# Cross-attention over 154 context rows and a mixture of experts on one core: context rows split 127 + 27 instead of 77 + 77, the 27 spread over four groups of the TensorE array

## The chip, the cores and the metric

The kernel runs on one core of a Trainium2 chip. The metric is the time of one execution on the device in microseconds (us). The kernel before takes 612.07 us, the median of three runs (611.69 to 616.27).

## The reference

All tensors are float32. There are B = 2 samples of S = 1024 tokens of width D = 256. Two layers follow each other. The first is three rounds of slot attention in which the 1024 tokens are the slots and 154 context rows per sample are the keys and values:

```
k = LN(ctx) @ wk + bk ; v = LN(ctx) @ wv + bv          # 154 rows per sample
slots = q_mu + exp(q_logsig) * LN(x)                   # 1024 rows per sample
for 3 rounds:
    q      = LN(slots) @ wq + bq
    logits = k @ q.T * 16                              # 154 x 1024
    attn   = softmax(logits, over the 1024 slots) + 1e-8
    attn   = attn / sum(attn, over the 154 context rows)
    slots  = (attn.T @ v) @ wu + bu + slots
    slots  = gelu(LN(slots) @ w1 + b1) @ w2 + b2 + slots
    slots  = LN(slots + cond)
x = x + slots
```

The second layer is a mixture of 32 experts (8 chosen per token) and two shared ones, added to x.

## The kernel before

One core runs five instruction streams, each written out by hand in order and tied by semaphores: `sync_program` (loads), `gpsimd_program` (POOL), `vector_program` (DVE), `scalar_program` (ACT) and `tensor_program` (PE). The order of the calls at the end of each program is the order of its engine, and an instruction that waits holds up all that stand behind it. A helper such as `logits` exists on several engines under the same name.

Tokens lie in four blocks of 512 (i = 0..3; blocks 0 and 1 are sample b = 0, 2 and 3 are sample 1; q = i % 2). A round r is done per block, and blocks and rounds are interleaved. The steps of one block and round are: `square` on ACT, `from_squares` on POOL and `normalise` on ACT make the normalised tile `hat`; `transpose_slots` on PE and `evacuate` on ACT make `hatT`; `logits` on PE multiplies the context (already projected through wk and wq, tile `kq`) with `hatT`; `maxima` and `exponent_bias` on DVE make the softmax bias, `exponent` on ACT the exponentials (with their row sums), `scale_values` on DVE multiplies the values by the inverse row sums; `attend` on PE multiplies exponentials and values in two halves of two 128-token tiles, and `attend` on DVE divides and adds to the slots. Then come a second normalisation, `hidden` (PE), `gelu` (ACT), `project_back` (PE), `residual`, `slot_moments` and `norm_slots` (DVE). Maximum, bias and scaling need both blocks of a sample, so there are six such steps (b, r).

The 154 context rows of a sample are two halves h of NH = 77 rows. `logits` (L1656) makes for each half a product of 128 x 512 per 128 of the width: four products per block, in PSUM banks `banks_of(i)[h]`:

```python
for h in range(2):
    j = 2 * b + h
    for dc in range(DC):
        mm = te.matmul(bank(banks_of(i)[h]), kq[:, dc, j * NH:j * NH + P], hatT[b][:, dc, span_of(i)], ...)
    mm.then_inc(first_mm[i], 1)
```

`attend` (L1671) adds for each token tile the two halves: per call two tiles by two halves, four products of 128 x 257 (the last column is the denominator). The small constant 1e-8 enters as one more row of values, row `EPS_ROW` = 96 of `vscaled`, made once by `eps_rows` (PE, L1860) and `copy_eps_rows` (DVE, L1083).

Before round 0 the set-up makes on PE `project_values`, `project_keys`, `value_rows(0..3)` (L1829, one per half j of each sample), `project_queries` (all L1634), `key_bias` (L1840, products with one column), `hidden_bias` (L1851). After the attention rounds, block by block, the router (`choose`, `rank`, `find_places`) and POOL's `dispatch` (L609, one indirect DMA per instruction) spread the tokens to the experts, and from about 327 us a loop over 159 tiles of expert work (L1880 to L2045) runs to the end. `dispatch` of blocks 0 and 1 runs while sample 1 is in its last round; the POOL steps of that round, `from_squares(2, 5)` and `from_squares(3, 5)`, stand in POOL's queue behind `dispatch(0, 13)` and `dispatch(0, 14)`.

Of the kernel before, what the change touches and what calls it, by code (L numbers as in the profile page):

```python
# [7 lines left out]
ALU = mybir.AluOpType  # L8
# [20 lines left out]
EPS_ROW = 96  # L29
# [67 lines left out]
def build(nc, x, ctx_in, rows_in, bias_in, cols_in, mats_in, gate_wT, experts, out, xrows, yrows):  # L97
    with ExitStack() as stack:
# [46 lines left out]
        kT, vT, kq_raw = (place(arena, J * D + (1 + i) * DC * J * NH, DC, J * NH) for i in range(3))  # L145
        tail = EARLY * WCOL
        attn = [place(arena, tail + b * 2 * S, 2, S) for b in range(B)]

        KQ_WIDE = J * NH + P - NH
        kq = place(arena, tail + 4 * S, DC, KQ_WIDE)  # L150
        at = tail + 4 * S + DC * KQ_WIDE
        values = place(arena[0:NH, :], at, J, VW)
# [3 lines left out]
        qk_bias = sb("qk_bias", [NH, J])  # L156
        b1g = sb("b1g", [P, DC])
        gel = [part(hat[:, i * TQ:(i + 1) * TQ, :], 0, DC, BANK) for i in range(NB)]
        eps_ones = sb("eps_ones", [NH, P])
# [11 lines left out]
        rowmax = sb("rowmax", [NH, J, Q])  # L171
        shifted = sb("shifted", [NH, J])
        expbias = sb("expbias", [NH, J])
        rowsum = sb("rowsum", [NH, J, Q])
        rowtotal = sb("rowtotal", [NH, J])
        rrow = sb("rrow", [NH, J])
        rden = sb("rden", [P, B * T])
        gwT = sb("gwT", [P, DC, E])
# [92 lines left out]
        ctx_moments, ctx_rstd, ctx_normed = sem("ctx_moments"), sem("ctx_rstd"), sem("ctx_normed")  # L271
# [3 lines left out]
        qk_sum, qk_ready = sem("qk_sum"), sem("qk_ready")  # L275
        w1g_ready, b1_sum, b1g_ready = sem("w1g_ready"), sem("b1_sum"), sem("b1g_ready")
# [13 lines left out]
        bias_ready = per_pair("bias")  # L290
        exp_done = per_pair("exp")
# [35 lines left out]
        def banks_of(i):  # L327
            b, q = divmod(i, Q)
            return 4 * b + q, 4 * b + 2 + q

# [42 lines left out]
        SETUP_END = -(-(J * D + 4 * DC * J * NH) // WCOL)  # L373
# [137 lines left out]
        def gpsimd_program():  # L511
# [8 lines left out]
            gp.memset(kq[:, :, J * NH:], 0.0).then_inc(pool_setup, 1)  # L520
            for b in range(B):
                gp.memset(vscaled[b][:, :, :], 0.0).then_inc(pool_setup, 1)
                gp.memset(attn[b][:, 0, :], 1.0).then_inc(pool_setup, 1)
# [5 lines left out]
            def context_rstd():  # L529
                gp.wait_ge(ctx_moments, 1)  # L530
# [189 lines left out]
        def vector_program():  # L720
# [5 lines left out]
            seq.add()  # L726
            for b in range(B):
                ve.memset(attn[b][:, 1, :], 1.0).then_inc(dve_setup, 1)
# [39 lines left out]
            def maxima(i, r):  # L768
                b, q = divmod(i, Q)
                for h in range(2):  # L770
# [857 lines left out]
        def tensor_program():  # L1628
# [193 lines left out]
            def value_rows(j):  # L1822
# [3 lines left out]
                if j >= 2:  # L1826
                    te.wait_ge(values_ready, j - 1)
# [292 lines left out]
```

## Time and profile before

| | us |
|---|---|
| median of three runs | 612.07 |
| the profiled execution | 613.26 |
| its span, first to last instruction | 612.0 |
| PE busy (share of the span) | 564.6 (92%) |
| PE weight loads | 420.7 (69%) |
| DVE, ACT, POOL busy | 407.2, 372.8, 364.7 |
| share of PE in the chain that ended last | 74% |

The profiled execution lies 1.26 us over its own span and 1.19 us over the median. Each engine's busy time is the sum of its instructions. A product of PE stands as MATMUL (PE) and LDWEIGHTS (PEld); the end of a MATMUL is modelled and includes the time that the last column needs through the array, so consecutive ones overlap in the rows, and the time that one takes in a stream is the distance of starts. "128*32" is the part of the array, rows by columns. "<-" behind an idle time names what ended it.

### The profile page before, as it was taken

The numbers are of one execution on the slowest core, as the hardware profiler recorded it, in microseconds if no ns is written. First come the engines' busy times: TensorE is split into PE (matmuls) and PEld (weight loads), VectorE is DVE, ScalarE is ACT, GpSimd is POOL, SyncE is SP. The second block draws the span as 40 slices with busy tenths as digits, with TensorE's granted clock in tenths as the row PEclk, the third lists the DMA queues.
The fourth block names the chain that finished last, engine by engine and source line by source line (L and its number), as shares of the span: only waits on it lengthen the run. The fifth ranks groups of instructions, "written<-read, shape, count | busy, mean of one in ns | idle before, by whom it ended". The sixth has DMA issues, their size and how long they took to land.

```text
span 612.0 us, 11524 instructions
## 1 busy us (share of the span) xinstructions
PE 564.6 (92%) x2677; PEld 420.7 (69%) x2677; DVE 407.2 (67%) x1554; ACT 372.8 (61%) x993; POOL 364.7 (60%) x414
## 2 busy tenths in 40 slices
PE   3989889889998898697998999999999999999996
PEld 2665557564866456354666888888788888888875
DVE  7976666976868887558766444444444444688897
ACT  3767779678685655652601665566566666677660
POOL 4344133621243377886777777777777777777740
PEclk9989999999999799799799999999999999999998
DMA  8999200000000023239374999876666666999966
GB/s 283 396 396 375 110 0 2 1 1 0 2 0 2 32 81 131 94 113 346 118 243 160 318 326 333 268 228 205 205 199 211 205 202 208 324 413 411 412 245 226
DMA packets 62063, 119.69 MB, mean 196 GB/s; under 512 B 8667, under 2 KB 45583, under 8 KB 59951
## 3 DMA queue, kind: packets, MB, share of 16 engines
q1 hardware_dynamic: 48079, 77.63, 37.4%
q0 software_dynamic: 13488, 41.04, 17.8%
q8 instruction: 25, 0.41, 0.3%
q10 hardware_dynamic: 432, 0.29, 0.2%
q14 instruction: 39, 0.32, 0.2%
HBM read 61.29 MB, written 57.64 MB: 194 GB/s over the span
## 4 chain that ended last, share of the span: by engine, by line
PE 74%; DVE 8%; ACT 5%; POOL 5%; DMA 4%; issue 3%; SPq 0%; DVEq 0%; POOLq 0%; ACTq 0%
PE ps L2023 21%; PE ps L2043 11%; PE ps L1682 6%; PE ps L1656 6%; PE ps L1671 5%; PE ps L1882 5%; PE ps L1695 5%; POOL xrows L609 4%; PE ps L2036 3%; PE ps L1642 3%; PE ps L1777 2%; PE ps L1783 2%; DMA tokrow<-yrows 2%; DMA arena<-yrows 1%; DVE stat L733 1%
## 5 line engine op out<-in xcount | busy, mean ns | idle before, releaser
L2023 PE MATMUL ps<-arena,mats 128*128 x636 | 164.3, 381 | 0.7 <-issue 0.7
L609 POOL DMA_INDIRECT xrows<-tokrow,place_of x128 | 125.9, 984 | 43.0 <-issue 37.5
L1267 DVE TENSOR_TENSOR mats<-ps,mats 128x128 f32<-128x128 f32 x159 | 46.3, 291 | 104.7 <-ACT mats L1453 101.6
L2023 PEld LDWEIGHTS ps<-arena,mats 128*128 128x128 f32 x636 | 108.5, 190 | 10.0 <-issue 1.4
L2043 PE MATMUL ps<-arena,mats 128*128 x318 | 95.9, 384 | 1.0 <-DVE mats L1274 1.0
L1453 ACT ACTIVATE mats<-ps 128x128 f32<-128x128 f32 x159 | 44.2, 278 | 57.7 <-PE ps L2023 57.3
L1446 ACT COPY mats<-ps 128x256 f32<-128x256 f32 x159 | 57.9, 364 | 11.8 <-PE ps L1882 11.8
L1395 ACT ACTIVATE hat<-tokrow,shift,rstd 128x256 f32<-128x256 f32 x96 | 49.7, 590 | 13.9 <-POOL shift L540 13.9
L2043 PEld LDWEIGHTS ps<-arena,mats 128*128 128x128 f32 x318 | 48.0, 191 | 13.6 <-issue 2.0
L1387 ACT ACTIVATE hat<-tokrow,total 128x256 f32<-128x256 f32 x96 | 47.5, 499 | 15.8 <-DVE tokrow L815 10.7
L545 POOL TENSOR_SCALAR var_eps<-variance 128x4 f32<-128x4 f32 x24 | 6.3, 264 | 83.5 <-ACT hat L1387 83.2
L704 POOL DMA_INDIRECT yrows<-hatT,mats x48 | 46.3, 964 | 14.6 <-issue 11.6
L1682 PE MATMUL ps<-hatT,arena 128*128 128x512 f32 x96 | 48.9, 657 | 4.3 <-ACT hatT L1402 4.3
L1695 PE MATMUL ps<-mats,hat 128*128 128x256 f32 x192 | 44.4, 384 | 4.5 <-ACT hat L1422 4.5
L704 POOL DMA_INDIRECT yrows<-tokrow,mats x38 | 39.1, 1030 | 11.6 <-issue 7.3
L2036 PE MATMUL ps<-ident,mats 128*128 128x128 f32 x159 | 43.8, 275 | 1.7 <-DVE mats L1267 1.6
L1656 PE MATMUL ps<-hatT,arena 128*128 128x512 f32 x96 | 43.2, 596 | 2.1 <-ACT hatT L1402 2.1
L1695 PEld LDWEIGHTS ps<-mats,hat 128*128 128x128 f32 x192 | 35.6, 190 | 13.7 <-ACT hat L1422 4.8
L1671 PE MATMUL ps<-arena 128*128 128x257 f32 x192 | 44.5, 385 | 0.1
L1671 PEld LDWEIGHTS ps<-arena 128*128 128x128 f32 x192 | 36.2, 192 | 6.9 <-DVE arena L804 1.2
L1682 PEld LDWEIGHTS ps<-hatT,arena 128*128 128x128 f32 x96 | 19.9, 212 | 27.1 <-issue 21.3
L1642 PE MATMUL ps<-ident,hat 128*128 128x128 f32 x192 | 28.5, 286 | 7.9 <-ACT hat L1395 5.5
(237 smaller groups left out, 1123.6 us busy)
## 6 DMA issues: line engine op xcount, KB each, us to landing
hat<-xrows SPq DMA_DIRECT2D x81, 160.0 KB
rows<-xrows SPq DMA_DIRECT2D x78, 160.0 KB
arena<-in_experts SPq DMA_DIRECT2D x4, 1920.0 KB, 19.3
xrows<-padrow SPq DMA_DIRECT2D x32, 160.0 KB
hat<-yrows SPq DMA_DIRECT2D x5, 1024.0 KB, 9.4
tokrow<-yrows SPq DMA_DIRECT2D x5, 1024.0 KB
hatT<-yrows SPq DMA_DIRECT2D x5, 1024.0 KB
xrows<-padrow SPq DMA_DIRECT2D x1, 4960.0 KB
```

The lines of the kernel that those rows point to most:

```text
L609: gp.indirect_dma_start(out=xrows[:, :], out_offset=bass.IndirectOffsetOnAxis(ap=place_of[:, g, k:k + 1], axis=0), in_=tokrow[:, g, :], in ...
L704: gp.indirect_dma_start(out=yrows[:, :], out_offset=bass.IndirectOffsetOnAxis(ap=scatter_to[:, n:n + 1], axis=0), in_=ybuf[y_place(n)], in ...
L1387: it = ac.activation(hat[:, g, :], slots[:, g, :], ACT.Square, bias=total[:, g:g + 1], scale=-float(D), accum_out=variance[:, g:g + 1])
L1395: ac.activation(into[:, g, :], source[:, g, :], ACT.Identity, bias=shift[:, g:g + 1], scale=rstd[:, g:g + 1]).then_inc(normed[i // Q], 1)
L1446: ac.copy(turned_row[u], bank(4 + u)[:, 0:D]).then_inc(row_copied, 1)
L1656: mm = te.matmul(bank(banks_of(i)[h]), kq[:, dc, j * NH:j * NH + P], hatT[b][:, dc, span_of(i)], start=dc == 0, stop=dc == DC - 1)
L1671: mm = te.matmul(bank(banks_of(i)[k])[:, 0:D + 1], attn[b][:, h, t * P:(t + 1) * P], vscaled[b][:, h, 0:D + 1], start=h == 0, stop=h == 1)
L1682: mm = te.matmul(bank(banks_of(i)[fc]), w1g[:, dc, fc * P:(fc + 1) * P], hatT[b][:, dc, span_of(i)], start=dc == 0, stop=dc == DC - 1)
L1695: mm = te.matmul(bank(banks_of(i)[k])[:, t * D:(t + 1) * D], gel[i][:, fc, s:s + P], mat("w2", fc), start=fc == 0, stop=fc == DC - 1)
L2023: mm = te.matmul(bank(6 + u)[:, 0:2 * I], turned_row[u][:, dc * P:(dc + 1) * P], arena[:, dc * D:(E - 1) * WCOL + (dc + 1) * D][:, bass.ds ...
L2036: te.transpose(bank(u)[:, 0:I], act[u], ident[:, :]).then_inc(act_turned, 1)
L2043: te.matmul(bank(2 + u)[:, 0:D], actT[u], arena[:, 2 * D:(E - 1) * WCOL + 3 * D][:, bass.ds(at, D)], start=True, stop=True).then_inc(down_ ...
```

## The change

Per sample the context rows become MAIN = 127 and LEFT = 27, with a row of `EPS` values as row 128 of the main part. The main part's products stay as they were for one half. The 27 rows use 32 of the array's columns or rows. In `logits` the four 128-token tiles of a block go to four column groups, giving a 128 x 128 result instead of 128 x 512; in `attend` the four tiles lie in four row groups. The maximum and the sum of a left row then lie spread over four groups of partitions, so new steps collect and spread them: `turn_peaks`, `spread_tops` and `sum_left` (PE), `top_left` and `left_bias` (DVE). `exponent_left` (ACT) is new, and `same_rows` (DVE) makes the 0/1 matrix `alike` once. `value_rows`, `key_bias` and `eps_rows` follow the new split.

```diff
 def logits(i, r):                                              # PE
-    for h in range(2):
-        j = 2 * b + h
-        for dc in range(DC):
-            mm = te.matmul(bank(banks_of(i)[h]), kq[:, dc, j * NH:j * NH + P],
-                           hatT[b][:, dc, span_of(i)], start=dc == 0, stop=dc == DC - 1)
-        mm.then_inc(first_mm[i], 1)
+    for dc in range(DC):
+        mm = te.matmul(bank(banks_of(i)[0]), kq[:, dc, b * N_CTX:b * N_CTX + P], hatT[b][:, dc, span_of(i)], ...)
+    mm.then_inc(first_mm[i], 1)
+    for dc in range(DC):
+        for t in range(TQ):
+            mm = te.matmul(bank(banks_of(i)[1])[t * LW:(t + 1) * LW, 0:P], kq_left[:, dc, b * LW:(b + 1) * LW],
+                           hatT[b][:, dc, (q * TQ + t) * P:(q * TQ + t + 1) * P], ...)
+    mm.then_inc(first_mm[i], 1)
+
+def turn_peaks(b, r):                                          # PE
+    te.wait_ge(left_peaks, 2 * past_left(b, r) - 1)
+    te.transpose(spare_of(b)[0:1, P:2 * P], left_peak[:, b:b + 1], ident[:, :]).then_inc(left_spread, 1)
+
+def spread_tops(b, r):                                         # PE
+    te.wait_ge(left_peaks, 2 * past_left(b, r))
+    for t in range(LG):
+        mm = te.matmul(spare_of(b)[t * LW:(t + 1) * LW, 2 * P:2 * P + 1], left_top[0:1, b, :], ident[0:1, 0:1], ...)
+    mm.then_inc(left_spread, 1)
+
+def sum_left(b, r):                                            # PE, waits for all exponentials of (b, r)
+    ...
+    for q in range(Q):
+        mm = te.matmul(spare_of(b)[:, 2 * P + 1:2 * P + 2], alike, rowsum[:, 2 * b + 1, q:q + 1], ...)
+    mm.then_inc(left_spread, 1)

 def attend(i, r, half):                                        # PE
     for k in range(2):
         t = q * TQ + 2 * half + k
-        for h in range(2):
-            mm = te.matmul(bank(banks_of(i)[k])[:, 0:D + 1], attn[b][:, h, t * P:(t + 1) * P],
-                           vscaled[b][:, h, 0:D + 1], start=h == 0, stop=h == 1)
+        te.matmul(bank(banks_of(i)[k])[:, 0:D + 1], attn[b][:, t * P:(t + 1) * P],
+                  vscaled[b][:, 0, 0:D + 1], start=True, stop=False)
+    for k in range(2):
+        at = slice((2 * half + k) * LW, (2 * half + k + 1) * LW)
+        mm = te.matmul(bank(banks_of(i)[k])[:, 0:D + 1], attn_left[b][at, q * P:(q + 1) * P],
+                       vscaled[b][at, 1, 0:D + 1], start=False, stop=True)

+def context_columns_of(dest, i, b, left, dc):                  # PE set-up: value_rows, key_bias
+    o = J * D + i * DC * J * NH + dc * J * NH + b * N_CTX
+    if not left:
+        return [(dest, place(arena, o, P))]
+    return [(dest[t * LW:(t + 1) * LW, :], place(arena, o + MAIN, LW)) for t in range(LG)]

 def maxima(i, r):                                              # DVE
-    for h in range(2):
+    for h, width in enumerate((BANK, P)):
...
-        ve.reduce_max(rowmax[:, 2 * b + h, q:q + 1], bank(banks_of(i)[h])[0:NH, :], AX.X)
+        ve.reduce_max(rowmax[:, 2 * b + h, q:q + 1], bank(banks_of(i)[h])[:, 0:width], AX.X)
 def exponent_bias(b, r):                                       # DVE: two halves -> left_peak and the main bias
+    ve.tensor_tensor(left_peak[:, b:b + 1], rowmax[:, n, 0:1], rowmax[:, n, 1:2], ALU.max).then_inc(left_peaks, 1)
...
+def top_left(b, r):                                            # DVE, waits for turn_peaks
+    ve.reduce_max(left_top[0:1, b, :], spare_of(b)[0:1, P:2 * P].rearrange("p (t n) -> p n t", n=LW), AX.X)
+def left_bias(b, r):                                           # DVE, waits for spread_tops
+    step(ve.tensor_tensor(shifted[:, n:n + 1], spare_of(b)[:, 2 * P:2 * P + 1], qk_bias[:, n:n + 1], ALU.add))
+    ve.tensor_scalar(expbias[:, n:n + 1], ...).then_inc(bias_ready[b], 1)
 def scale_values(b, r):                                        # DVE: main part, then
+    ve.wait_ge(left_spread, 3 * past_left(b, r))
+    step(ve.reciprocal(rrow[:, n:n + 1], spare_of(b)[:, 2 * P + 1:2 * P + 2]))
+    ve.tensor_scalar(vscaled[b][:, 1, :], values[:, n, :], rrow[:, n:n + 1], real[:, 0:1], ALU.mult, ALU.mult)
 def exponent(i, r):                                            # ACT: one 127 x 512 instead of two 77 x 512
+def exponent_left(b, r):                                       # ACT: 128 x 128 for each q
```

In the orders: DVE has `top_left(0, 0)`, `left_bias(0, 0)` between `exponent_bias(0, 0)` and `spread_slots(3)`; for (1, 0) `top_left` behind `residual(0, 0)` and `left_bias` behind `slot_moments(0)`; for (0, 1) `left_bias` behind `attend(3, 0, 1)`; for (0, 2) `scale_values` moves behind `maxima(3, 1)` and `exponent_bias(1, 1)`; for (1, 2) `top_left`, `shared_product(0, 1)`, `left_bias`, `find_places(1)`. PE has, of the lines that matter:

```diff
 hidden_bias()
+turn_peaks(0, 0)
+spread_tops(0, 0)
 transpose_slots(2, 0)
+sum_left(0, 0)
 attend(0, 0, 0)
...
 project_back(1, 0)
+sum_left(1, 0)
 attend(2, 0, 0)
...
 transpose_slots(2, 1)
+turn_peaks(0, 1)
 attend(3, 0, 1)
+spread_tops(0, 1)
 hidden(2, 0)
+sum_left(0, 1)
 attend(0, 1, 0)
...
 transpose_slots(3, 2)
+turn_peaks(0, 2)
 logits(2, 1)
+spread_tops(0, 2)
 logits(3, 1)
+sum_left(0, 2)
 attend(0, 2, 0)
+turn_peaks(1, 1)
 attend(1, 2, 0)
+spread_tops(1, 1)
 attend(0, 2, 1)
 attend(1, 2, 1)
+sum_left(1, 1)
 attend(2, 1, 0)
...
 rank(1)
+turn_peaks(1, 2)
 shared_down(0)
+spread_tops(1, 2)
 count_runs(0)
+sum_left(1, 2)
 attend(2, 2, 0)
```

## Rows read from the trace of the kernel before

**Rows 1.** Windows view: busy time of each engine by stretch, with granted clock.

```profile
core 0: us, PE busy (x) PEld busy (x) DVE busy (x) ACT busy (x) POOL busy (x), PEclk, DMA share, GB/s
40.00:60.00 20.00, 20.00 (x77) 13.52 (x76) 11.10 (x40) 14.09 (x35) 10.85 (x25) 0.94 1.07 386
...
140.00:160.00 20.00, 19.95 (x67) 11.57 (x67) 12.36 (x46) 14.77 (x39) 1.63 (x4) 1.00 0.00 1
```

**Rows 2.** The chain that ended last, 21 to 49 us: start, duration, piece.

```profile
21.28 1.73 PE ps L1829 x8
...
27.46 2.15 PE ps L1840 x32
...
34.39 0.34 DVE shifted L782 x2
...
36.55 1.64 DVE tokrow L750 x8
38.41 0.79 DVE arena L1083 x2
...
41.21 7.54 PE ps L1671 x32
48.75 0.87 PE ps L1642 x8
```

**Rows 3.** The same chain, 80 to 250 us.

```profile
80.63 3.43 PE ps L1656 x8
...
97.62 6.93 PE ps L1671 x32
...
148.28 6.87 PE ps L1656 x16
155.14 12.13 PE ps L1671 x56
...
250.39 0.21 POOL var_eps L545
```

**Rows 4.** Timeline of PE, 239 to 243 us, around four products in 32 columns.

```profile
238.81 1.89 PE L1794 MATMUL ps<-shared,hat 128*128 128x256 f32 x8
240.63 0.29 PE L1740 MATMUL ps<-routing,block_sum 128*32 128x1 f32 x4
240.84 2.00 PE L1671 MATMUL ps<-arena 128*128 128x257 f32 x8
```

**Rows 5.** Timeline of PE, 34 to 37 us: `eps_rows` and `hidden_bias`.

```profile
34.62 1.97 PE L1860 MATMUL ps<-arena,eps_ones 77*128 77x257 f32 x8 [0.60 <-DVE arena L1055]
36.43 0.95 PE L1851 MATMUL ps<-cols,mats 128*128 128x1 f32 x8
```

**Rows 6.** Groups by line and shape, 0 to 260 us: busy, mean ns.

```profile
L1412 ACT ACTIVATE arena<-ps,expbias 77x512 f32<-77x512 f32 x24 | 16.1, 679 | 5.7 <-DVE expbias L788 5.7
L772 DVE TENSOR_REDUCE rowmax<-ps 77x1 f32<-77x512 f32 x24 | 16.1, 684 | 14.9 <-PE ps L1656 14.7
...
L804 DVE TENSOR_SCALAR arena<-arena,rrow 77x258 f32<-77x258 f32 x12 | 3.9, 363 | 0.2
...
L797 DVE RECIPROCAL rrow<-rowtotal 77x2 f32<-77x2 f32 x6 | 1.0, 162 | 0.2
...
L916 DVE TENSOR_TENSOR mats<-ps,mats 128x128 f32<-128x128 f32 x2 | 0.6, 285 | 1.1 <-PE ps L1725 1.1
```

**Rows 7.** Timeline of PE, DVE and ACT around (1, 0), 70 to 81 us.

```profile
70.07 3.69 PE L1695 MATMUL ps<-mats,hat 128*128 128x256 f32 x16 [1.07 <-ACT hat L1422]
...
73.70 1.28 DVE L832 TENSOR_TENSOR tokrow<-ps,tokrow 128x512 f32<-128x512 f32 x2
...
80.33 0.51 ACT L1387 ACTIVATE hat<-tokrow,total 128x256 f32<-128x256 f32 x1 [0.43 <-DVE tokrow L750]
```

**Rows 8.** Timeline of PE and ACT around (1, 2), 236 to 250 us.

```profile
236.98 3.72 PE L1794 MATMUL ps<-shared,hat 128*128 128x256 f32 x16 [0.81 <-DVE hat L1013]
...
248.00 0.49 ACT L1387 ACTIVATE hat<-tokrow,total 128x256 f32<-128x256 f32 x1
```

More of the change, by code:

```diff
@@ L28 @@
 ATTN_EPS = 1e-8
-EPS_ROW = 96
+MAIN = P - 1
+LEFT = N_CTX - MAIN
+LW = 32
+LG = P // LW
+LEFT_ORDER = [(0, 0), (1, 0), (0, 1), (0, 2), (1, 1), (1, 2)]
+EPS_ROW = P - LW
 VW = D + 2
@@ new lines, in exponent_bias @@
+                ve.tensor_tensor(left_peak[:, b:b + 1], rowmax[:, n, 0:1], rowmax[:, n, 1:2], ALU.max).then_inc(left_peaks, 1)
+                step(ve.scalar_tensor_tensor(out=shifted[:, m:m + 1], in0=rowmax[:, m, 0:1], scalar=rowmax[:, m, 1:2],
+                                             in1=qk_bias[:, m:m + 1], op0=ALU.max, op1=ALU.add))
+                ve.tensor_scalar(expbias[:, m:m + 1], qk_bias[:, m:m + 1], shifted[:, m:m + 1], SHARPEN,
+                                 ALU.subtract, ALU.mult).then_inc(bias_ready[b], 1)
@@ L793, in scale_values @@
                 for i in range(b * Q, (b + 1) * Q):
                     ve.wait_ge(exp_done[i // Q], past(i, r, 2))
[L795 to L798 removed]
+                step(ve.tensor_tensor(rowtotal[:, m:m + 1], rowsum[:, m, 0:1], rowsum[:, m, 1:2], ALU.add))
@@ L799, in scale_values @@
+                step(ve.reciprocal(rrow[:, m:m + 1], rowtotal[:, m:m + 1]))
                 if r == 0:
                     ve.wait_ge(values_ready, J)
-                    ve.wait_ge(pool_setup, 2 + 2 * B)
-                for h in range(2):
-                    j = 2 * b + h
-                    ve.tensor_scalar(vscaled[b][0:NH, h, :], values[:, j, :], rrow[:, j:j + 1], None, ALU.mult
-                                     ).then_inc(vscaled_ready[b], 1)
+                    ve.wait_ge(pool_setup, 2 + B)
+                    ve.wait_ge(eps_ready, B)
+                    ve.wait_ge(dve_setup, 5 + B)
@@ L1104, in vector_program @@
             exponent_bias(0, 0)
+            top_left(0, 0)
+            left_bias(0, 0)
             spread_slots(3)
@@ L1118, in vector_program @@
             residual(0, 0)
+            top_left(1, 0)
             slot_moments(0)
+            left_bias(1, 0)
             norm_slots(0, 0)
@@ L1130, in vector_program @@
             exponent_bias(0, 1)
+            top_left(0, 1)
             attend(3, 0, 1)
+            left_bias(0, 1)
             scale_values(0, 1)
@@ L1151, in vector_program @@
             exponent_bias(0, 2)
+            top_left(0, 2)
             maxima(2, 1)
-            scale_values(0, 2)
+            left_bias(0, 2)
             maxima(3, 1)
             exponent_bias(1, 1)
+            scale_values(0, 2)
+            top_left(1, 1)
             attend(0, 2, 0)
+            left_bias(1, 1)
             attend(1, 2, 0)
@@ L1189, in vector_program @@
             exponent_bias(1, 2)
+            top_left(1, 2)
             shared_product(0, 1)
+            left_bias(1, 2)
             find_places(1)
@@ L1910, in tensor_program @@
             hidden(0, 0)
+            turn_peaks(1, 0)
             transpose_slots(1, 1)
```

182 lines of the change are left out of this document (115 added, 67 removed).

## The prediction

> **What bounds the kernel now.** I read the windows first, then the chain that ended last, then the timelines around each place where the change adds a step. By the windows PE is busy for nearly all of its time while the attention rounds run [rows 1]; the chain runs over PE for long stretches, through the logits (L1656) and attends (L1671) among others [rows 2, 3]. So PE's stream counts there, but so do the steps between softmax and attend, since PE works in order and stands still when one is late: at 34.39 us the chain leaves PE for DVE's bias and comes back only at 41.21 [rows 2]. From about 219 to 250 us POOL's row of dispatches carries it [rows 3]. The expert loop is not touched; what the first 327 us gain or lose moves the end.
>
> The distance of starts gives PE's prices. A written product is two records. Logits: eight records in 3.43, so 0.43 each for 512 columns [rows 3]. Attends: 32 in 6.93, so 0.217 each for 257 columns [rows 3]. A transpose of 128 columns: 0.87 / 8 = 0.109 [rows 2].
>
> **Products in groups.** A block's logits keep four records of 512 columns (1.72) and get 16 records of 128 columns, each 0.107 by the price per column, in four column groups. One after the other they cost 16 x 0.107 = 1.72, as much as the half that they replace; with all four groups at once 1.72 / 4 = 0.43, though 16 starts of narrow products take 0.64 (0.04 each: 0.29 less the 0.17 of the last, over three distances, [rows 4]). No row shows two groups at work together. I take a value between the ends. The two records of a product use the same group, so the second waits for the first, and as the records start in their order, the next group's first record waits for the second to start. Then only neighbours overlap: 8 x 0.107 + 0.107 + 8 x 0.03 (part of a start) = 1.2.
>
> Going into a narrow form and back has a price that rows show. The last of eight L1794 starts at 240.32 (238.81 + 7 x 0.216) and has its 256 columns in by 240.54; the first narrow record starts at 240.63, 0.09 late. Behind it eight L1671 take 2.00 where the pace makes 0.38 + 7 x 0.217 = 1.90, 0.1 more [rows 4]. Part may be the semaphore wait there, so the bounds are 0 and 0.2 for in and out; I take 0.2. Logits: 1.72 + 0.2 + 1.2 = 3.1 against 3.43, a gain of 0.33, between a loss of 0.2 and a gain of 0.9.
>
> The Trainium skill, "TensorEngine Tiling (Array Packing)", Key Properties, says that changing the tiling mode drains TensorE. A whole drain each way, the 0.16 us that a record lasts beyond its columns, would make 0.33 of the 0.2, and the sum some 5 us longer; the trace shows less, and I stay with it.
>
> Attends: per half four records stay (0.87); the other four become four of 32 rows, two tiles of two records. By the same order three steps remain of four, 0.65 and a start: 0.87 + 0.2 + 0.67 = 1.74, what it costs now. Bounds: 0.2 more (no overlap) and 0.2 less (both tiles at once). Sum over the attends: 0.
>
> **The set-up.** `value_rows(1)` and `(3)` turn from four records of 256 columns (0.87) to 16, in four groups: by the same rule 9 x 0.215 + 0.24 + 0.2 = 2.4, 1.5 more each (0.2 to 2.8). `key_bias`, 32 records in 2.15 [rows 2], gets two main parts of eight records at 0.107, the pace of L1851 [rows 5], and two left parts of 32 narrow ones at 0.04: 1.7 + 2.6 + 0.4 for the forms = 4.7, 2.5 more. The two logits give 0.66 back. Set-up: 3.0 + 2.5 - 0.66 = +4.8, all on the chain [rows 2].
>
> **From bias to attend, (0, 0).** Now 34.39 to 41.21, 6.8. In it DVE does the bias, `spread_slots(3)`, the eps rows and the scaling. In the new order DVE may not go on to `spread_slots(3)` before `left_bias`, which needs `spread_tops`, and `turn_peaks` stands on PE behind `eps_rows` (1.97, now with two changes of form) and `hidden_bias` (0.95) [rows 5]. From the bias on: PE reaches `turn_peaks` at 3.1, its result is there at 3.5, `top_left` at 3.75, `spread_tops` (eight narrow starts, form, end) at 4.3, `left_bias` at 4.75. Then as now `spread_slots(3)`, 3.45 in the gap between 34.9 and the eps copies at 38.41 [rows 2], and the copies 0.8: 9.0. Main scaling to 9.75; meanwhile `transpose_slots(2, 0)` and `sum_left` (four records, 0.43, and 0.2 until it can be read) on PE to 10.5; then reciprocal 0.16 and scaling 0.36 [rows 6] with their hand-overs: attend at 11.2. Loss 4.4. If PE took the turn ahead of the eps rows, it would be 2 less; that is not the order.
>
> **(1, 0).** The two logits save 0.66, the turn costs 0.15 ahead of a short PE wait. The rest of PE's extra work fits its idle 1.07 [rows 7]. But `scale_values(1, 0)` now ends behind `sum_left`, which stands behind `project_back(1, 0)`, done at 73.6 [rows 7]: + 0.1 + 0.43 + 0.2, reciprocal and scaling 0.6 = 74.95. `residual(1, 0)` on DVE, now at 73.70, waits for it, and behind it `norm_slots(1, 0)`, for which ACT waits at 80.33 [rows 7]: +1.25. Sum +0.75.
>
> **(0, 1).** `logits(1, 1)` saves 0.33. On PE `turn_peaks` (0.3), `spread_tops` (0.55) and `sum_left` (0.45) stand in a full stream, and behind `sum_left` PE waits 0.75 for read, reciprocal and scaling. Sum +1.7.
>
> **(0, 2) and (1, 1).** Four logits in a row [rows 3] save 1.32; turn and spread 0.85. `scale_values(0, 2)` is moved behind `maxima(3, 1)` and the bias of (1, 1), so from the end of `logits(3, 1)` DVE does a left maximum (0.3, from the 128-column 0.285), peak, bias (0.16 + 0.3 + 0.2), sum, reciprocal and two scalings before attend: 2.4 in which PE stands, where attend now follows at once (155.14, [rows 3]). +1.95. For (1, 1): turn 0.3, spread 0.55, sum 0.45, wait 0.75: +2.05.
>
> **(1, 2).** `spread_tops(1, 2)` stands behind `shared_down(0)` on PE (236.98 to 240.7, [rows 8]). `left_bias(1, 2)` holds DVE until 241.9; `find_places(1)`, `count_runs`, `sum_left` and the scaling follow, attend at 244.7 instead of 240.84 [rows 4]: 3.9. It is covered in part: ACT's last square of block 2 starts at 248.00 and is read at 248.5 [rows 8], POOL comes to it at 250.39 [rows 3]. 3.9 - 1.9 = +2.0.
>
> **What gets shorter.** ACT's exponentials go per (b, r) from four of 0.68 to two and two of some 0.4; DVE's maxima from four of 0.68 to two and two of 0.29 [rows 6]. In (0, 0) DVE's stall swallows it; elsewhere it is in the steps above or lies beside PE's stream. I count no more, at most 0.8 for each of six, 5 in all.
>
> **Sum.** 4.8 + 4.4 + 0.75 + 1.7 + 1.95 + 2.05 + 2.0 = 17.7. The profiled execution of before is 613.26, so 631.0; its distance to the median, 1.2, off: 629.8, say 630. A change under 1%, some 6 us, is about what a measurement of this kernel can't tell from none.
>
> **Rivals.**
>
> A. All four groups at once. For: nothing in the rows forbids it. Against: two records per product, in order. The nine logits on the chain are 0.55 shorter (0.64 in place of 1.2), 19 half attends 0.19, two value rows 1.3: 5.0 + 3.6 + 2.6 = 11. 619. "TensorE: Matmul & The Clock Gate", Measured speedup vs the span model, in the Trainium skill, has three column groups at 2.38 times; no run here shows it so far.
>
> B. The other side: all groups at once and changes of form free, the 0.2 in rows 4 being the wait alone. 9 logits, 19 attends and 12 other changes on the chain, 40 x 0.2 = 8 less: 611, not slower. A half attend is then 1.35, a block's logits 2.35; it decides from the point where both come down to that. With the 5 of shorter softmax steps it is 606.
>
> C. The change doesn't do what it says: narrow products run one after another. 9 x 0.53 + 19 x 0.2 + 2.6 = 11 more: 641. For: no row shows two at once.
>
> Unpriced: a wait of 4 us ahead of the first attends may lower PE's clock for longer than now, where it is 0.94 over 40 to 60 us [rows 1], 1.2 us at half pace already lost. And PE waits elsewhere may take up a part of what I add.
>
> **Chances.** Forecast 0.52, A 0.18, B 0.14, C 0.16. The range leaves out half of B and a little of C: 612 to 642; the forecast's own is 622 to 636. Faster by over 1%: 0.06, from B. Within: 0.16, the rest of B and a part of A. Slower: 0.78.
>
> **What would show it.** In the chain, attend (0, 0) some 9 us later than 41.2. In the timelines, `logits` of a block 3.1 and a half attend 1.74 from start to start; 2.6 and 1.5 would show A, 3.6 and 1.9 C. DVE should stand before `top_left(0, 0)` and `left_bias(1, 2)`, PE before attend (0, 2). What would make the number wrong above all: the overlap of groups, which moves 30 places at once, and steps that hide where I count them.

## The result and the profile after

The changed kernel takes 640.22 us (median of 10 runs, 632.70 to 644.09) beside 613.34 us for the kernel before (10 runs): ratio 1.0404 [1.0363, 1.0445], slower, 10 us above the forecast of 630 and inside its range of 612 to 642. Executions that come out clearly longer at a lower clock are left out of every ratio here, and the profiled execution (643.33 us, clock 0.936) is such a one, but e2 below, profiled in an execution of 639.29 us, shows the same half-clock stretches. The profiled execution's span is 641.9, 29.9 more than the span of before; three of these 29.9 are this one execution's distance to its median. The time was lost ahead of the expert loop, as forecast. This table has the starts of PE's first record of a step, read from PE's timelines of both kernels, and what each stretch adds:

| start of | before | after | added since the line above |
|---|---|---|---|
| first attend (0, 0) | 41.01 | 48.17 | +7.2 |
| `logits(2, 0)` | 49.46 | 62.59 | +6.0 |
| first attend (0, 1) | 97.46 | 112.16 | +1.6 |
| first attend (0, 2) | 154.98 | 169.70 | 0.0 |
| `logits(2, 2)` | 216.90 | 239.30 | +7.7 |
| first attend (1, 2) | 240.84 | 268.59 | +5.3 |
| end of the span | 612.0 | 641.9 | +2.1 |

Two groups of numbers explain it. The first is what the products in groups cost. PE's timeline of the changed kernel; L1936 is `value_rows`, L1722 and L1727 are the two halves of a block's logits, L1763 the next attend:

```profile
34.12 1.04 PE L1936 MATMUL ps<-mats,arena 128*32 128x256 f32 x16
...
93.10 1.98 PE L1722 MATMUL ps<-hatT,arena 128*128 128x512 f32 x4
95.01 0.64 PE L1727 MATMUL ps<-hatT,arena 128*32 128x128 f32 x16
95.58 1.13 PE L1763 MATMUL ps<-arena 128*128 128x257 f32 x4
```

From 93.10 to 95.58 a block's logits take 2.48, against 3.43 before [rows 3]. The 16 narrow records take 0.57 from start to start of what follows; one after the other, at the 0.107 that the prediction worked out for 128 columns, they would need 1.7. So three groups are at work at a time on average (1.7 / 0.57), though the two records of one product use the same group. A `value_rows` of 16 narrow records takes 1.04, not the 2.4 of the forecast.

The second is PE's clock. The windows of the changed kernel, columns as in [rows 1]; the granted clock stands ahead of the last two numbers:

```profile
40.00:60.00 20.00, 14.52 (x50) 9.04 (x44) 10.94 (x48) 8.09 (x26) 3.91 (x18) 0.52 1.07 386
...
160.00:180.00 20.00, 16.94 (x108) 9.34 (x109) 9.45 (x45) 9.64 (x27) 0.00 (x0) 0.91 0.00 1
180.00:200.00 20.00, 20.00 (x72) 12.59 (x71) 10.83 (x41) 13.63 (x35) 8.89 (x11) 0.74 0.00 1
```

Over 40 to 60 us the clock is 0.52, where it was 0.94 [rows 1]; half is 1.2 GHz, the lower of its two levels. From 180 to 200 us PE is busy all the time by its records, and the clock is 0.74. What that does to an attend shows in PE's timeline around (1, 1); L1763 are the four records over 128 rows of a half attend, L1767 the four of 32 rows, L1749 is `sum_left(1, 1)`:

```profile
176.55 1.13 PE L1763 MATMUL ps<-arena 128*128 128x257 f32 x4
177.62 0.70 PE L1767 MATMUL ps<-arena 32*128 32x257 f32 x4
178.25 0.61 PE L1749 MATMUL ps<-rowsum,arena 128*128 128x1 f32 x4
179.57 1.13 PE L1763 MATMUL ps<-arena 128*128 128x257 f32 x4 [0.71 <-DVE arena L842]
180.63 1.10 PE L1767 MATMUL ps<-arena 32*128 32x257 f32 x4
181.66 2.08 PE L1763 MATMUL ps<-arena 128*128 128x257 f32 x4
183.67 1.23 PE L1767 MATMUL ps<-arena 32*128 32x257 f32 x4
184.83 2.08 PE L1763 MATMUL ps<-arena 128*128 128x257 f32 x4
```

Ahead of this wait a half attend takes 1.70 from start to start (176.55 to 178.25), about the 1.74 of before. Then PE waits 0.71 for DVE's scaling, runs one more set of main products at full pace, and from 180.63 on the same half attend takes 3.17 (181.66 to 184.83). Half attends at 3.17 stand in three places: all four of (0, 0), two of (1, 1) with a part of the one ahead and the one behind, three of (1, 2) with a part of the first. At 1.47 each, with eight transposes between those of (1, 1) that take 1.97 instead of 1.04 and with the parts, that is 5.9 + 4.9 + 4.9 = 15.7 of the 29.9 (before loses some 0.6 of the same kind at (0, 0) itself).

More steps of the changed kernel run at half clock: the logits behind `key_bias`, the logits behind attend (0, 0), two half attends of (0, 2), and the router's products (L1803) with the shared ones behind them. PE's timeline of the changed kernel, then the router's products before:

```profile
30.10 3.30 PE L1722 MATMUL ps<-hatT,arena 128*128 128x512 f32 x4
...
172.22 1.90 PE L1763 MATMUL ps<-arena 128*128 128x257 f32 x4
174.06 0.70 PE L1767 MATMUL ps<-arena 32*128 32x257 f32 x4
...
245.72 3.62 PE L1803 MATMUL ps<-gwT,hatT 128*128 128x32 f32 x16 [1.05 <-ACT hatT L1490]
```

```profile
223.31 1.97 PE L1707 MATMUL ps<-gwT,hatT 128*128 128x32 f32 x16 [1.05 <-ACT hatT L1429]
```

Against the same steps at full clock they lose about 1.6, 1.1, 1.6 and 3.3 (the shared products take 3.61 against 1.96), 7.6 more. The first of them has no idle time ahead of it: PE comes from the 80 records of one column each of `key_bias`.

The steps between softmax and attend, in the timeline of PE and DVE at (0, 0); L1957 is `hidden_bias`, L1734 `turn_peaks`, L808 `top_left`, L1125 the eps copies, L1709 `transpose_slots(2, 0)`:

```profile
38.29 1.05 PE L1957 MATMUL ps<-cols,mats 128*128 128x1 f32 x8
39.20 0.27 PE L1734 MATMUL ps<-ident,left_peak 128*1 128x128 f32 x1
39.51 0.28 DVE L808 TENSOR_REDUCE arena<-ps 1x32 f32<-1x128 f32 x1 [3.40 <-PE ps L1734]
...
44.83 1.97 PE L1709 MATMUL ps<-ident,hat 128*128 128x128 f32 x8 [4.75 <-DVE arena L1125]
...
46.59 0.85 PE L1749 MATMUL ps<-rowsum,arena 128*128 128x1 f32 x4
...
48.17 2.08 PE L1763 MATMUL ps<-arena 128*128 128x257 f32 x4 [0.73 <-DVE arena L842]
```

DVE stands 3.40 before `top_left(0, 0)`, as forecast, because `turn_peaks` is behind `hidden_bias` on PE. PE in turn waits 4.75 for the eps copies, and its transposes then run at half clock (1.97 for eight, as at 39.24 us before). At (0, 2) and (1, 2), from the same timelines:

```profile
169.70 1.27 PE L1763 MATMUL ps<-arena 128*128 128x257 f32 x4 [1.70 <-DVE arena L842]
...
267.08 0.26 PE L1836 MATMUL ps<-routing,block_sum 128*32 128x1 f32 x4 [1.70 <-DVE block_sum L961]
267.27 0.61 PE L1749 MATMUL ps<-rowsum,arena 128*128 128x1 f32 x4
268.59 1.17 PE L1763 MATMUL ps<-arena 128*128 128x257 f32 x4 [0.71 <-DVE arena L842]
269.69 1.23 PE L1767 MATMUL ps<-arena 32*128 32x257 f32 x4
```

PE waits 1.70 ahead of attend (0, 2), and 1.70 and 0.71 ahead of attend (1, 2); the row products behind the latter (1.23) are at half clock again.

### The profile page after: what moved, and what is told of

It reads as the page before. It is cut to its first block, busy times and chain, and to the rows that moved or that the text cites. A ratio compares the mean times of both kernels' runs of the same rounds, so it can differ in the third digit from the quotient of the medians.

```text
span 641.9 us, 12145 instructions
## 1 busy us (share of the span) xinstructions
PE 583.0 (91%) x2971; PEld 420.6 (66%) x2971; DVE 410.8 (64%) x1579; ACT 369.6 (58%) x993; POOL 359.5 (56%) x412
## 4 chain that ended last, share of the span: by engine, by line
PE 73%; DVE 12%; ACT 6%; DMA 5%; issue 2%; POOL 1%; SPq 0%; DVEq 0%; ACTq 0%; POOLq 0%
PE ps L2147 18%; PE ps L2167 9%; PE ps L1778 6%; PE ps L1791 5%; PE ps L1763 5%; PE ps L1988 5%; PE ps L1767 3%; PE ps L1709 3%; PE ps L1722 3%; DMA hat<-yrows 3%; PE ps L1873 3%; PE ps L2160 2%; PE ps L1879 2%; PE ps L1890 2%; PE ps L1803 2%
## 5 line engine op out<-in xcount | busy, mean ns | idle before, releaser
L561 POOL TENSOR_SCALAR var_eps<-variance 128x4 f32<-128x4 f32 x24 | 4.7, 196 | 110.3 <-ACT hat L1441 110.2
L1778 PE MATMUL ps<-hatT,arena 128*128 128x512 f32 x96 | 48.7, 655 | 3.7 <-ACT hatT L1456 3.7
L1763 PE MATMUL ps<-arena 128*128 128x257 f32 x96 | 37.1, 524 | 5.5 <-DVE arena L842 5.3
L1709 PE MATMUL ps<-ident,hat 128*128 128x128 f32 x192 | 32.0, 306 | 10.4 <-ACT hat L1449 4.9
L1709 PEld LDWEIGHTS ps<-ident,hat 128*128 128x128 f32 x192 | 23.6, 153 | 22.4 <-ACT hat L1449 11.9
L1456 ACT COPY hatT<-ps 128x512 f32<-128x512 f32 x48 | 25.5, 586 | 18.6 <-PE ps L1709 18.5
```

What stands on the lines that cost most here:

```text
L1709: tr = te.transpose(bank(banks_of(i)[dc])[:, t * P:(t + 1) * P], source[:, g, dc * P:(dc + 1) * P], ident[:, :])
L1763: te.matmul(bank(banks_of(i)[k])[:, 0:D + 1], attn[b][:, t * P:(t + 1) * P], vscaled[b][:, 0, 0:D + 1], start=True, stop=False)
L1778: mm = te.matmul(bank(banks_of(i)[fc]), w1g[:, dc, fc * P:(fc + 1) * P], hatT[b][:, dc, span_of(i)], start=dc == 0, stop=dc == DC - 1)
```

## The experiments

Open after the result was the clock. Two theories: the form of the left products (32 rows) lowers it (R), or the new waits lower it and the form has no part (W). All runs and what they gave; the median is over all executions of a run (4 to 10), each ratio is to the kernel before measured beside it, and "clock" is the mean granted clock of the profiled execution, 0.978 for the kernel before and 0.936 for the changed one:

| run | median us | ratio to before | clock |
|---|---|---|---|
| e1_all_rows | 632.86 | 1.0294 [1.0257, 1.0330] | 0.961 |
| e2_turn_early | 639.07 | 1.0394 [1.0368, 1.0421] | 0.937 |
| e3_both | 630.75 | 1.0250 [1.0214, 1.0286] | 0.958 |
| e4_before_rows | 615.31 | 0.9998 [0.9965, 1.0031] | 0.978 |
| e5_before_hold | 616.95 | 1.0045 [1.0014, 1.0075] | 0.972 |
| e6_rows_hold | 624.07 | 1.0158 [1.0115, 1.0201] | 0.959 |
| e7_no_collect | 625.98 | none given (617.06 to 628.84; before 613.40) | 0.947 |
| e8_one_group | 648.57 | 1.0574 [1.0494, 1.0653] | 0.945 |
| e9_scale_first | 630.37 | 1.0236 [1.0197, 1.0276] | 0.956 |
| e10_no_collect_scale | 611.69 | 0.9942 [0.9914, 0.9969] | 0.962 |
| e11_no_collect_rows | 614.14 | 0.9981 [0.9956, 1.0007] | 0.972 |
| e12_all_waits | 625.27 | 1.0150 [1.0096, 1.0204] | 0.963 |

**The form or the waits.** e1 gives the left products of the attends all 128 rows, so that each also sums over the other tiles' rows; e2 moves the first turn of peaks ahead, which shortens the wait at (0, 0); e3 does both.

```diff
 e1, e3: attend
-    at = slice((2 * half + k) * LW, (2 * half + k + 1) * LW)
-    mm = te.matmul(..., attn_left[b][at, q * P:(q + 1) * P], vscaled[b][at, 1, 0:D + 1], ...)
+    mm = te.matmul(..., attn_left[b][:, q * P:(q + 1) * P], vscaled[b][:, 1, 0:D + 1], ...)
 e2, e3: PE's order
-eps_rows()
-hidden_bias()
 turn_peaks(0, 0)
 spread_tops(0, 0)
+eps_rows()
+hidden_bias()
```

> The changed kernel, but each attend multiplies the left part over all 128 rows of the exponentials instead of the 32 of its group (it adds the other three groups' products, so the output differs; number and length of the records are the same, the form is the full array). Theory R (products that use 32 of the array's 128 rows keep TensorE's granted clock low): the mean clock goes from about 0.94 to about 0.97, the half attends of (0, 0) from 3.17 to 1.75 us, the time from 640 to about 620. Rival W (the clock falls because PE stands and waits ahead of the attends): clock and time stay within 1%, 636 to 642.

> The changed kernel, with turn_peaks(0, 0) and spread_tops(0, 0) on PE ahead of eps_rows and hidden_bias. DVE's wait of 3.4 us ahead of top_left(0, 0) should fall to about 0.4 and the first attend come some 2.5 to 3 us sooner. Theory R: the attends of (0, 0) still run at half clock (3.17 us per half), time 637, 2 to 3 us less. Rival W: with the wait gone the clock stays up in these attends, 1.70 per half, and the time falls by 8 or more, to 632.

> Both edits: left products over all 128 rows (output differs as in the first) and the early turn. Theory R: 617, the sum of both gains (20 and 3). Rival W: no more than the early turn alone, about 632. What is left over the 613 of before is then what waits and additional steps cost, less what the four column groups save.

e1 falls between the two expectations: 7.4 us faster than the changed kernel, still 18 slower than before. PE's timeline of e1 at (0, 0), where L1766 are the left products:

```profile
49.59 1.92 PE L1766 MATMUL ps<-arena 128*128 128x257 f32 x4
51.31 1.92 PE L1763 MATMUL ps<-arena 128*128 128x257 f32 x4
53.02 1.30 PE L1766 MATMUL ps<-arena 128*128 128x257 f32 x4
54.16 1.03 PE L1763 MATMUL ps<-arena 128*128 128x257 f32 x4
```

With all rows the clock comes back in the second half attend (1.92 to 1.03 for four records); with 32 rows it did not in four. e2's first attend starts at 45.65 instead of 48.17, but its half attends still take 3.17 until 58.3, and its median is 1 us lower: a wait that is shorter but still there is worth little here. e3 comes out 2 us below e1, far from the 617 of R. At (0, 2) PE waits 1.71 in e1's timeline too, and the records behind it stay at full pace (1.13 and 1.03 for four): with all rows the clock does not fall there at all, while in the changed kernel it fell within the first half attend (1.27 and 1.23 from 169.70). So the form takes part, against W; whether it does so alone, as R has it, comes next.

**The form alone, the wait alone, and both, in the kernel before.** e4 puts the 32-row form into the kernel before (its second half of each product then sums only 32 of the 77 rows). e5 instead leaves its products alone and puts `condition_rows()` and four fills of a buffer between the eps copies and `scale_values(0, 0)` on DVE, so that PE waits longer. e6 does both.

```diff
 e4, e6: attend
-    for h in range(2):
-        mm = te.matmul(..., attn[b][:, h, t * P:(t + 1) * P], vscaled[b][:, h, 0:D + 1], ...)
+    te.matmul(..., attn[b][:, 0, t * P:(t + 1) * P], vscaled[b][:, 0, 0:D + 1], start=True, stop=False)
+for k in range(2):
+    mm = te.matmul(..., attn[b][at, 1, t * P:(t + 1) * P], vscaled[b][at, 1, 0:D + 1], start=False, stop=True)
 e5, e6: DVE's order
-scale_values(0, 0)
 condition_rows()
+hold_back()
+scale_values(0, 0)
```

> The kernel before, but in attend the second half's product uses 32 of its 128 rows, rows 32 t to 32 t + 31 for token tile t (it leaves out the other rows, so the output differs); nothing else of the change. Theory R: the clock falls during the attends, mean from 0.978 to below 0.96, half attends at 3.1 us in several places, time 613 to 625 or more. Rival W: no new waits, so the clock stays, half attends 1.70, time 611 to 614.

> The kernel before with nothing of the change; DVE does condition_rows and four fills of a free tile (some 2 us) ahead of scale_values(0, 0), so that PE stands some 2 us longer between transpose_slots(2, 0) and the first attend. Theory H (products in 32 rows don't bring the clock down in a full stream, but hold it down once a wait has lowered it): the attends are whole here, the clock comes back within some 5 us, half attends of (0, 0) mostly 1.74; 615 to 618. Rival L (how long the clock stays low depends on the waits alone): the same here; this run is the measure for the next.

> The same hold of DVE, and the left attend products in 32 of 128 rows as in e4_before_rows (rows left out, so the output differs). Theory H: the clock stays at the lower level through the four half attends, about 3.1 us each, so some 4 to 6 us more than e5_before_hold: 619 to 624. Rival L: as e5_before_hold, 615 to 618, half attends 1.70 once the clock is back.

PE's timelines at (0, 0): first e4 (L1670 main, L1675 32 rows), then e5 (all products of the four half attends in one line), then e6 (L1675 main, L1680 32 rows):

```profile
42.35 1.83 PE L1670 MATMUL ps<-arena 128*128 128x257 f32 x4
44.11 0.70 PE L1675 MATMUL ps<-arena 32*128 32x257 f32 x4
44.75 1.13 PE L1670 MATMUL ps<-arena 128*128 128x257 f32 x4
```

```profile
43.94 10.15 PE L1676 MATMUL ps<-arena 128*128 128x257 f32 x32 [1.34 <-DVE arena L804]
```

```profile
45.51 2.08 PE L1675 MATMUL ps<-arena 128*128 128x257 f32 x4 [1.35 <-DVE arena L804]
47.52 1.23 PE L1680 MATMUL ps<-arena 32*128 32x257 f32 x4
48.67 2.08 PE L1675 MATMUL ps<-arena 128*128 128x257 f32 x4
...
55.02 2.08 PE L1675 MATMUL ps<-arena 128*128 128x257 f32 x4
```

The form alone costs nothing in three of e4's four executions (ratio 0.9998) and takes no more time per half attend. The fourth took 623.30 us at a mean clock of 0.957, about what e6 shows; it has no profile, so what it lost, and where, is not shown. The wait alone makes the 32 records take 10.15, where PE's timeline of the kernel before has 7.74, and costs 2.8 us:

```profile
41.01 7.74 PE L1671 MATMUL ps<-arena 128*128 128x257 f32 x32
```

Both together keep all four half attends at 3.17 and cost 9.7 us, three times as much. (1.7 us of e6's profiled execution are lost elsewhere, before the wait: its logits behind `key_bias` run at half clock, 5.21 for a block against 3.51 in e5.) So R falls with e4, and with e6 the theory that only the length of a wait counts. H fits best: a PE that stands still, or has little to do, falls to the lower clock; a stream of 128-row products brings it back within some products; a stream that mixes 32-row ones in keeps it down for longer, in e6 as long as it lasts. That is no strict rule: e4's first half attend here, and the changed kernel at (0, 2) (four row records in 0.70 again at 174.06), come back within such a stream.

**Are the groups at work together?** e8 puts the 16 narrow products of a block's logits into one column group; the left logits of the other three tiles are overwritten.

```diff
-for dc in range(DC):
-    for t in range(TQ):
-        mm = te.matmul(bank(...)[t * LW:(t + 1) * LW, 0:P], ...)
+for t in range(TQ):
+    for dc in range(DC):
+        mm = te.matmul(bank(...)[0:LW, 0:P], ...)
```

> The changed kernel, but all 16 narrow records of a block's logits go to one column group (the other three groups get no logits, so the output differs; tile by tile, both parts of the width in turn). If the groups overlap fully as the trace of after reads (16 records in 0.64 with the end), one group makes them 1.72 to 1.8, a block's logits 3.6 instead of 2.48, nine places on the chain: about 649. If the step that I forecast held (neighbours only), 645; if the groups didn't overlap, 640 as the changed kernel.

```profile
98.99 1.98 PE L1722 MATMUL ps<-hatT,arena 128*128 128x512 f32 x4
100.91 1.93 PE L1727 MATMUL ps<-hatT,arena 128*32 128x128 f32 x16
102.77 1.13 PE L1763 MATMUL ps<-arena 128*128 128x257 f32 x4
```

In PE's timeline the same 16 records take 1.86 from start to start in one group (100.91 to 102.77) and 0.57 in four, and the run's 648.57 us is what its expectation gives for full overlap. The Trainium skill, "TensorEngine Tiling (Array Packing)", Key Properties, says that different tiles can run their products in parallel; this pair of runs agrees (1.86 against 0.57), for products of two records too.

**The collecting.** e7 takes out `turn_peaks`, `top_left`, `spread_tops` and `sum_left`: each of the four groups keeps its own maximum and sum, so the softmax of the 27 rows is another one. e10 also puts `scale_values(0, 2)` back to where the kernel before has it, and e11 gives e10's left products all rows as in e1.

```diff
 e7, e10, e11: PE's and DVE's orders, all six (b, r)
-turn_peaks(b, r)
-top_left(b, r)
-spread_tops(b, r)
-sum_left(b, r)
 e9, e10, e11, e12: DVE's order
 left_bias(0, 2)
+scale_values(0, 2)
 maxima(3, 1)
 exponent_bias(1, 1)
-scale_values(0, 2)
```

> The changed kernel without its collecting steps: no turn_peaks, top_left, spread_tops, sum_left; each of the four groups of a left row uses its own maximum and its own sum (so the output differs). All products in groups stay. Theory H: without the waits the clock stays near 0.975 although the 32-row products are there; logits save 0.95 on nine places of the chain and the set-up costs 1 to 2, so 604 to 610, below the 614 of before. Rival R (the 32-row form lowers the clock by itself): mean clock 0.94 to 0.95, 620 or more.

> The run e7_no_collect (625.98 us; each group keeps its own maximum and sum, so part of the computation is left out) with scale_values(0,2) put back ahead of maxima(3,1). There PE waited 2.35 us at 156 us and then ran seven half attends at 3.17 us through 179 us. Theory H: the wait falls below 1 us, the seven half attends take 1.70 us, 7 x 1.47 = 10.3 and 1.5 for the wait go: 612 to 617 us. Theory S (the fall belongs to that stream of mixed products and not to the wait): only the wait goes, 624 to 625 us. 618 to 622 us: part of each.

> The run e10 with the left products of attend over all 128 rows instead of 32 (part of the computation left out as in e7, and each left product sums over the other groups' rows too). If waits of over a microsecond are the one way into the low clock and e10 has none left in the attends (theory H), this changes nothing: within 3 us of e10. If 32-row products lower or hold the clock without such a wait (theory S), this is the faster by the half attends that e10 runs at 3.17 us: 8 to 12 us below e10, 612 to 616 us.

e7 missed what H gave it by 16 us. Its trace says why, for the profiled execution (623.91 us): a wait that I had not counted stayed. `scale_values(0, 2)` still stood behind `maxima(3, 1)`. (Another of its four executions took 617.06 us at a mean clock of 0.968, so not each loses as much.) PE's timeline and the window behind it:

```profile
156.06 1.44 PE L1755 MATMUL ps<-arena 128*128 128x257 f32 x4 [2.35 <-DVE arena L840]
```

```profile
160.00:180.00 20.00, 20.00 (x56) 11.19 (x55) 9.51 (x42) 7.53 (x26) 5.13 (x7) 0.50 0.00 0
```

PE waited 2.35 and then, busy throughout, fell to 0.50: the first of seven half attends took 2.52, the other six 3.17 (156.06 to 177.59). With that one instruction group moved back (e10), the wait is 0.91 and the attends run at full pace; PE's timeline of e10:

```profile
154.56 1.13 PE L1755 MATMUL ps<-arena 128*128 128x257 f32 x4 [0.91 <-DVE arena L840]
155.62 0.70 PE L1759 MATMUL ps<-arena 32*128 32x257 f32 x4
156.25 1.13 PE L1755 MATMUL ps<-arena 128*128 128x257 f32 x4
```

The two profiled executions differ by 12.0 us (623.91 and 611.87; the medians, over all executions, by 14.3), of which the wait is 1.4 and the seven half attends 9.7: as H had it, and far from the 1 to 2 of the rival. e11 then wins nothing (0.9981 against 0.9942): without waits that let the clock fall, the form is free, as in e4's profile.

**With the kernel's own arithmetic.** e9 has the order of e2 and `scale_values(0, 2)` moved back. e12 also shortens the waits at (0, 0) and (1, 2) by order alone.

```diff
 e12: DVE's order
 left_bias(0, 0)
-spread_slots(3)
 copy_eps_rows()
 scale_values(0, 0)
+spread_slots(3)
 e12: PE's order
+sum_left(0, 0)
 transpose_slots(2, 0)
-sum_left(0, 0)
...
 turn_peaks(1, 2)
+spread_tops(1, 2)
 shared_down(0)
-spread_tops(1, 2)
+sum_left(1, 2)
 count_runs(0)
-sum_left(1, 2)
```

> The changed kernel with its first turn of peaks moved ahead (as in the run e2_turn_early, 639.07 us), and with scale_values(0,2) put back where the kernel before has it, ahead of maxima(3,1). Its arithmetic is that of the changed kernel. There PE waits 1.70 us for VectorE before the first half attend of (0,2), then runs at a granted clock of 0.61 to 0.50 in most of 168 to 192 us. If the wait is what lowers the clock and the 32-row products hold it down (theory H), the wait falls to about 0.7 us, the six or seven half attends behind it run at 1.70 instead of 3.17 us where they did not, and the time falls by 1 for the wait and 3 to 8 for the clock: 630 to 635 us. If the fall comes of the stream itself there and not of the wait (theory S), only the wait is saved: 637 to 639 us.

> The run e9_scale_first (630.37 us, the arithmetic of the changed kernel) with two more waits shortened by order alone. At (0,0): copy_eps_rows and scale_values(0,0) ahead of spread_slots(3) on VectorE, sum_left(0,0) ahead of transpose_slots(2,0) on PE; there PE waited 1.25 and 0.72 us and ran four half attends at 3.17 us from 44.27. At (1,2): spread_tops(1,2) ahead of shared_down(0) and sum_left(1,2) ahead of count_runs(0); there PE waited 1.70 and 0.76 us and ran four half attends at 3.17 us from 254.87. Theory H (a wait lowers the clock, the 32-row products hold it down): first attend at about 42, the four half attends at 1.70 us, 2 + 5.9 us less; at (1,2) 2 + 5.9 us less: 614 to 619 us, mean clock 0.97. Theory S (the fall belongs to the places): only the waits go, 625 to 628 us. 619 to 625: one of the two places recovers.

e9 is 8.7 us faster than e2 (9.7 by the ratios) for a wait that is 1 us shorter (0.71): H again, and (0, 2) and (1, 1) run at full clock. At (1, 1) PE waits 0.71 in both, and only e2 falls there, so the length of a wait does not decide by itself. Nor is it the small products of the collecting: e9 has them all at these two places and stays up, e7 has none and falls at (0, 2). e12, 621.34 us in its profiled execution and 625.27 in the median, comes out at "one of the two places recovers", and its timeline shows that it is so:

```profile
36.11 3.63 PE L1966 MATMUL ps<-arena,eps_ones 127*128 127x257 f32 x8
...
44.00 1.92 PE L1763 MATMUL ps<-arena 128*128 128x257 f32 x4
45.85 1.23 PE L1767 MATMUL ps<-arena 32*128 32x257 f32 x4
...
252.33 1.14 PE L1763 MATMUL ps<-arena 128*128 128x257 f32 x4 [0.50 <-DVE arena L842]
253.39 0.70 PE L1767 MATMUL ps<-arena 32*128 32x257 f32 x4
```

At (1, 2) attend starts 3.9 us sooner behind `logits(2, 2)` than in the changed kernel (25.4 instead of 29.3, of which 1.6 is the router's products, at full clock here) and runs at full clock. At (0, 0) PE no longer waits at all between 36.11 and the attends, but the clock had fallen already within the eps rows (3.63, against 2.56 in the changed kernel and 2.58 in e9, which has the same PE instructions up to there), and the four half attends stayed at 3.17. Here H's first half, that it takes a wait right ahead, does not hold; its second half does. None of these versions comes under the kernel before.

## Why the prediction came out as it did

The sign was right, and the added waits stand where I had put them. The mechanism was right only in part: two terms were wrong in opposite directions, and the one that makes most of the loss, the lower clock, was known and left without a price. That the time lies in the range is luck. By the number alone rival C's 641 would fit best, and the timelines rule it out.

- **Products in groups.** The step that failed is "Then only neighbours overlap": a block's logits measured 2.48 where it gave 3.1. "All four groups at once" (rival A, with 0.64 for the narrow part) was near, with 0.57 measured. The 0.2 for in and out was right too: four main records need 1.72, take 1.82 ahead of the narrow ones when they come behind 128-row transposes (66.98 to 68.80), and 1.91 when they come behind 32-row products (93.10 to 95.01), so about 0.1 for each way, against rival B. Rival A's 619 fell all the same, by the clock; rival C is what e8 shows, and its 1.86 is far from the 0.57.
- **Half attends.** 1.74 forecast, 1.70 measured at full clock: 1.07 up to the row products (0.87 and 0.20 for both changes of form, as taken) and 0.63 for these, where I had 0.67. Rival A's 1.5 did not come: it is right for the column groups alone.
- **The set-up.** +4.8 forecast. `eps_rows` starts at 35.80 instead of 34.62 [rows 5]: +1.2. `value_rows`, 1.04 instead of 2.4, was mis-sized by the same overlap; `key_bias` with its 80 records takes 2.59 from start to start against 2.17 before, +0.4 where I had +2.5. 1.6 of the stretch is the logits at half clock, so without it the set-up is 0.4 shorter than before.
- **From bias to attend (0, 0).** +4.4 forecast; 7.2 less 1.2 is +6.0. Step by step the order was as written: DVE's wait, `left_bias` done near 40.55, eps copies at 43.99. The rest, some 1.3, is that transposes and `sum_left` already run at half clock; the transposes did so before too (1.97 at 39.24), and I had them at 0.87.
- **(1, 0) and (0, 1).** 0.75 + 1.7 = 2.45 forecast, 1.6 measured between `logits(2, 0)` and attend (0, 1), of which 1.1 is half clock.
- **(0, 2).** +1.95 forecast, 0.0 measured: the PE wait of 1.70 is there, and the four logits save nearly three times what I gave them (0.95 each, 0.33 forecast).
- **(1, 1).** +2.05 forecast; +7.7 up to `logits(2, 2)`, of which 4.9 is half clock at (1, 1) and 1.6 at (0, 2): 1.2 remain.
- **(1, 2).** +2.0 forecast; 5.3 + 2.1, where the half clock alone loses 3.3 ahead of the attends and 4.9 in them: nothing remains, some of it is covered, as I had it. The attend is late by more than the 3.9 that I had, in part for the reason given (`spread_tops` behind `shared_down`) and in part by these 3.3.

Summed up: the half clock adds 15.7 + 1.3 + 7.6 = 24.6 of the 29.9, where I forecast none. The other 5.3 are the steps and products, where I forecast 17.7: from the set-up on -0.4 + 4.7 + 0.6 + 0.0 + 1.2 - 0.8. Much of that difference is the overlap, in the set-up and the logits, and `key_bias`. The half clock stood in the text as "Unpriced", with the reason that a wait "may lower PE's clock for longer than now". I gave it no price because no row of before showed an attend with narrow rows at half clock; the row that would have bounded it was there: the attends of (0, 0) take 7.54 against 6.93 for the same 32 records later [rows 2, 3], so half the pace for all four half attends would have been some 7 us a place. The number was near only because the two errors offset each other.

How the loss splits by experiment, by the ratios: putting `scale_values(0, 2)` back saves 9.7 us (e2 to e9), shortening the waits at (0, 0) and (1, 2) another 5.3 (e9 to e12, whose intervals touch), and leaving the collecting out the last 12.8 (e12 to e10). What is left of the change then is a gain of 3.9 us by the medians, 0.9942 [0.9914, 0.9969]: under 1%, though its interval leaves out 1. That is not the narrow products alone, but all of the change except its collecting, with a part of the computation left out; the collecting costs more than it.

Not settled is when the clock falls and when it comes back. At (0, 0) it came back within the first half attend in e4, e7 and e10, all with 32-row products and a wait shortly before, and did not in the changed kernel, e2, e6, e9 and e12. The same instructions don't always give the same clock either: the logits behind `key_bias` ran at half clock, in whole or in part, in the profiles of the changed kernel (30.10 above), e2, e3 and e10, and at full clock in those of e1, e7, e9, e11 and e12, though nothing ahead of them differs in PE's order; e9's timeline:

```profile
31.27 1.98 PE L1722 MATMUL ps<-hatT,arena 128*128 128x512 f32 x4
```

And the shared products ahead of (1, 2) take 3.57 to 3.66 in e4, e5 and e6 too, which have the order of the kernel before there, so 1.6 of the 3.3 need not be the change's. Some of the loss differs from execution to execution. The 128-row transposes at 187.99 in the changed kernel are followed by a return to full pace, which fits H but is one place. A version whose left products have all 128 rows and the right sums (values set to zero outside each tile's rows) was not tried.

## What to carry to other kernels

Price a change of TensorE's work by the clock as well as by columns: a wait of one or two microseconds ahead of a stream that mixes narrow products in can cost several times its own length in what runs behind it, so find the half-clock stretches of the trace first and ask which new wait lands ahead of which stream. Narrow products in four column groups took a third of the time that they take in one (0.57 against 1.86), but what has to be gathered again from the groups (a maximum, a sum) is a chain over PE and DVE, and its place in each engine's order decides more than its instructions. When an experiment misses its number, look in its trace for a wait that it left in.

## What the hardware showed that I had not expected

- A TensorE busy in every microsecond by its records can stay at the lower clock: over 160 to 180 us e7 shows 20.00 busy at 0.50, in half attends that mix 128-row and 32-row products. The Trainium skill, "TensorE: Matmul & The Clock Gate", What's actually happening, says that the throttled state is the default and that activity releases it; e1 agrees, where 128-row products brought the clock back (1.92 to 1.03 for four records); e7's trace shows that records lying end to end need not do so. Why is not shown.
- Sixteen records of 128 columns, two per product, in four column groups are through in 0.57 us, although both records of a product use one group; in one group they take 1.86.
- Going from 128-column or 128-row products to 32-wide ones costs PE about 0.1 us, and so does the way back. In e4's timeline four main records of an attend take 0.96 up to the row products when they come behind logits (156.09 to 157.05) and 1.06 when they come behind row products (157.69 to 158.75), where their pace makes 0.87. What the 0.63 of the row products is made of stays open.
- The lower clock can begin with no wait ahead of it: in the changed kernel's profile the logits from 30.10 us on run at half clock right behind 80 records of one column each, which PE had worked through without a gap.
